# The last layer's expert rows: a list from one-hot products, gathers, and adds into the output

## The edit

The last layer's list is made as in the first layer: VectorE writes one-hot matrices for each token's tile (of 24) and lane (of 128), and 32 matmuls give, for each slot, the token number plus one and the share. GpSimd gathers each expert's 384 rows by that list from a plain copy of the normalized tokens in DRAM, which the boundary stage stores, two experts ahead. The residual with the bias, now added on VectorE, is stored into the output itself, the scaled rows are added there, and the final copy is gone, as are the zero-fill in the first layer, the second copy of the tokens and the small copies of owner and share. In both lists the one-hot lane matrix is now the stationary operand, so that the product comes out with slots on the partitions; the first layer's copy and transposition of the list fall away.

```diff
@@ -463,7 +455,7 @@
         core.deviation_ready.close(1)
 
 
...
@@ -1645,17 +1622,6 @@
             nc.gpsimd.memset(units_of[:, 0:4:3, :], 1.0)
             pool.drain()
             pool.sem_inc(S.zeros_ready.sem, 1)
-            if layer == 0:
-                nc.gpsimd.memset(zeros[:, :, :], 0.0).then_inc(S.zero_ready.sem, 1)
-                pool.wait_ge(S.zero_ready.sem, 1)
-                nc.gpsimd.tensor_copy(zeros[:, :, D], col(core, "spill")).then_inc(S.zero_ready.sem, 1)
-                S.zero_ready.close(2)
-                pool.wait_ge(S.zero_ready.sem, 2)
-                pool.wait_ge(S.weights_in.sem, 96)
-                for e in range(EXPERTS):
-                    pool.dma_start(rows[e * CAPACITY:(e + 1) * CAPACITY, :].rearrange("(r p) d -> p r d", p=P), zeros[:, :, :]
-                                   ).then_inc(S.rows_zero.sem, 16)
-                pool.wait_ge(S.rows_zero.sem, 16 * EXPERTS)
...
+    PART = 2 * IMAGES // 4
...
@@ -2141,6 +2121,13 @@
             nc.tensor.matmul(ps[0:SEQ, banks[1], 0:P], S.seqc[:, at3:at3 + SEQ], chosen, start=True, stop=True)
             nc.tensor.matmul(ps[0:SEQ, banks[1] + 1, 0:P], S.con[0:SEQ, CON["ones"][0]:CON["ones"][0] + SEQ], chosen,
                              start=True, stop=True).then_inc(S.product_ready.sem, 1)
+            for n in range(2 * IMAGES):
+                k, i = divmod(n, IMAGES)
+                if n % PART == 0:
+                    pe.wait_ge(S.lane_ready.sem, S.lane_ready.value(0, n // PART + 1))
+                last = nc.tensor.matmul(list_ps, in_lane[:, k, i, :], told[:, k, i, :, :].rearrange("p v t -> p (v t)"),
+                                        start=n == 0, stop=n == 2 * IMAGES - 1)
+            last.then_inc(S.list_made.sem, 1)
...
-
-            nc.vector.memset(before[:, 0, :], 0.0)
+            base = core.con[0:SEQ, CON["base"][0]:CON["base"][0] + EXPERTS]
+
+            nc.vector.tensor_copy(before[:, 0, :], base)
             nc.vector.tensor_copy(before[:, 1:, :], count[:, 0:IMAGES - 1, :])
             dve.drain()
             old, new = before, work
@@ -2214,26 +2202,49 @@
                                     before[:, :, :], ALU.add)
             nc.vector.tensor_tensor(second[:, :, :], second[:, :, :], first[:, :, :], ALU.subtract)
             dve.drain()
-            base = core.con[0:SEQ, CON["base"][0]:CON["base"][0] + EXPERTS].unsqueeze(1).broadcast_to(shape)
-            for k, chosen in enumerate((first, second)):
-                def picked(values, out):
-
-                    nc.vector.tensor_tensor(work[:, :, :], chosen[:, :, :], values, ALU.mult)
-                    dve.drain()
-                    nc.vector.tensor_reduce(out, work[:, :, :], AX.X, ALU.add)
-                    dve.drain()
-                picked(ranks[:, :, :], top[:, 0, :])
-                picked(base, top[:, 1, :])
-                picked(lv, top[:, 2, :])
-
-                nc.vector.tensor_scalar(top[:, 3, :], top[:, 0, :], float(CAPACITY), DROPPED, ALU.is_ge, ALU.mult)
-                nc.vector.scalar_tensor_tensor(shares[k], top[:, 0, :], float(CAPACITY), top[:, 2, :],
-                                               ALU.is_lt, ALU.mult)
-                nc.vector.tensor_tensor(top[:, 4, :], top[:, 0, :], top[:, 1, :], ALU.add)
-                dve.drain()
-                nc.vector.tensor_tensor(slots[:, k, :], top[:, 4, :], top[:, 3, :], ALU.add)
-                dve.drain()
-                dve.sem_inc(S.slots_ready.sem, 1)
+            nc.vector.scalar_tensor_tensor(work[:, :, :], ranks[:, :, :], -float(CAPACITY),
+                                           base.unsqueeze(1).broadcast_to(shape), ALU.add, ALU.is_ge)
+            dve.drain()
+            nc.vector.scalar_tensor_tensor(ranks[:, :, :], work[:, :, :], DROPPED, ranks[:, :, :], ALU.mult, ALU.add)
+            dve.drain()
+            nc.vector.tensor_tensor(cand[:, :, :], first[:, :, :], ranks[:, :, :], ALU.mult)
+            nc.vector.tensor_tensor(work[:, :, :], second[:, :, :], ranks[:, :, :], ALU.mult)
+            dve.drain()
+            nc.vector.tensor_reduce(at[:, 0, :], cand[:, :, :], AX.X, ALU.add)
+            nc.vector.tensor_reduce(at[:, 1, :], work[:, :, :], AX.X, ALU.add)
+            dve.drain()
+            nc.vector.tensor_scalar(tile[:, :, :], at[:, :, :], 1.0 / P, -63.5 / P, ALU.mult, ALU.add)
+            dve.drain()
+            nc.vector.tensor_scalar(tile[:, :, :], tile[:, :, :], ROUND, ROUND, ALU.add, ALU.subtract)
+            dve.drain()
+            nc.vector.scalar_tensor_tensor(lane[:, :, :], tile[:, :, :], -float(P), at[:, :, :], ALU.mult, ALU.add)
+            lanes = CON["lane"][0]
+            wide = [SEQ, 2, IMAGES, COLS]
+            nc.vector.tensor_tensor(in_tile, core.con[0:SEQ, lanes:lanes + COLS].unsqueeze(1).unsqueeze(1).broadcast_to(wide),
+                                    tile[:, :, :].unsqueeze(3).broadcast_to(wide), ALU.is_equal)
+            dve.drain()
+            token = col(core, "place", SEQ)[:, 0:IMAGES]
+            nc.vector.tensor_tensor(told[:, :, :, 0, :], in_tile, token.unsqueeze(1).unsqueeze(3).broadcast_to(wide), ALU.mult)
+            nc.vector.tensor_tensor(told[:, :, :, 1, :], in_tile, top[:, 0:2, :].unsqueeze(3).broadcast_to(wide), ALU.mult)
+            part = [SEQ, PART, P]
+            for n in range(4):
+                k, i = divmod(n * PART, IMAGES)
+                nc.vector.tensor_tensor(in_lane[:, k, i:i + PART, :], core.con[0:SEQ, lanes:lanes + P].unsqueeze(1).broadcast_to(part),
+                                        lane[:, k, i:i + PART].unsqueeze(2).broadcast_to(part), ALU.is_equal)
+                dve.drain()
+                dve.sem_inc(S.lane_ready.sem, 1)
+            nc.vector.tensor_tensor(S.h[:, :, :], S.h[:, :, :], row(core, "b3", SEQ).unsqueeze(1).broadcast_to([SEQ, IMAGES, D]),
+                                    ALU.add).then_inc(S.h_ready.sem, 1)
+
...
+            nc.vector.tensor_copy(listed[:, :, :], list_ps.rearrange("p (v t) -> p v t", v=2))
+            dve.drain()
+            nc.vector.tensor_scalar(source[:, :], listed[:, 0, :], 1.0, 1.0, ALU.max, ALU.subtract)
+            nc.vector.tensor_scalar(moved[:, :], listed[:, 0, :], 0.5, NOWHERE, ALU.is_lt, ALU.mult)
+            dve.drain()
+            nc.vector.scalar_tensor_tensor(target[:, :], moved[:, :], -1.0, listed[:, 0, :], ALU.add, ALU.add)
+            dve.drain()
+            dve.sem_inc(S.list_ready.sem, 1)
             return
...
@@ -2422,8 +2435,7 @@
     logits_ps = ps[0:SEQ, 1, :]
     before_ps = ps[0:SEQ, 2, 0:P]
     count_ps = ps[0:SEQ, 3, 0:P]
-    list_ps = ps[0:2 * COLS, 4, 0:P]
...
@@ -2489,11 +2501,9 @@
                 k, i = divmod(n, IMAGES)
                 if n % (2 * IMAGES // QUARTERS) == 0:
                     pe.wait_ge(S.lane_ready.sem, n // (2 * IMAGES // QUARTERS) + 1)
-                last = nc.tensor.matmul(list_ps, told[:, k, i, :, :].rearrange("p v t -> p (v t)"), in_lane[:, k, i, :],
+                last = nc.tensor.matmul(list_ps, in_lane[:, k, i, :], told[:, k, i, :, :].rearrange("p v t -> p (v t)"),
                                         start=n == 0, stop=n == 2 * IMAGES - 1)
             last.then_inc(S.list_made.sem, 1)
-            pe.wait_ge(S.list_copied.sem, 1)
-            nc.tensor.transpose(turned_ps, by_tile, ident[0:2 * COLS, 0:2 * COLS]).then_inc(S.list_made.sem, 1)
 
             pe.wait_ge(S.owner_ready.sem, 1)
...
@@ -2653,9 +2663,7 @@
                 dve.sem_inc(S.lane_ready.sem, 1)
 
             dve.wait_ge(S.list_made.sem, 1)
-            nc.vector.tensor_copy(by_tile, list_ps).then_inc(S.list_copied.sem, 1)
-            dve.wait_ge(S.list_made.sem, 2)
-            nc.vector.tensor_copy(listed[:, :, :], turned_ps.rearrange("p (v t) -> p v t", v=2))
+            nc.vector.tensor_copy(listed[:, :, :], list_ps.rearrange("p (v t) -> p v t", v=2))
             dve.drain()
...
-            sp.dma_start(total[0:TOKENS, :].rearrange("(i s) d -> s i d", s=SEQ), S.h[:, :, :]).then_inc(S.stored.sem, 16)
+            sp.dma_start(final.rearrange("(i s) d -> s i d", s=SEQ), S.h[:, :, :]).then_inc(S.stored.sem, 16)
             for e in range(1, EXPERTS):
                 load_weights(e, 0)
-                load_rows(e)
                 load_weights(e, 1)
+            sp.wait_ge(S.stored.sem, 16)
             sp.wait_ge(S.y_out.sem, S.y_out.value(EXPERTS - 1, 16 * CR))
-            sp.dma_start(final, total[0:TOKENS, :]).then_inc(S.stored.sem, 16)
-            sp.wait_ge(S.stored.sem, 32)
 
         @block.tensor
         def _(pe):
             w1 = halves[0][:, :, :].rearrange("p h (k n) -> p h k n", k=DK)
             w2 = halves[1][:, :, :].rearrange("p h (k n) -> p h k n", k=HK)
             def transposes(e, k):
-                pe.wait_ge(S.xb_in.sem, S.xb_in.value(e, 16))
+                pe.wait_ge(S.xb_in.sem, S.xb_in.value(e, 16 * CR))
 
                 pe.wait_ge(S.xb_ready.sem, S.xb_ready.value(e, k))
...
@@ -2839,7 +2843,6 @@
```

(138 more changed lines are left out.)

18 lines of the change are left out of this document (removed).

## What the kernel has to compute

```python
def _L3_ffn_ref(x, w_router, w1, w2, bias):
    ...
    capacity = int(CAPACITY_FACTOR * TOP_K * T / E)
    scores = jax.nn.softmax(xf @ w_router, axis=-1)
    expert_weights, top_experts = jax.lax.top_k(scores, TOP_K)
    ...
    order = jnp.argsort(flat_e, stable=True)
    ...
    offsets = jnp.arange(N) - starts[bin_ids]
    valid = offsets < capacity
    slot = jnp.where(valid, bin_ids * capacity + offsets, E * capacity)
    src = order // TOP_K
    xb = jnp.zeros((E * capacity + 1, hs), x.dtype).at[slot].set(xf[src])
    xb = xb[:-1].reshape(E, capacity, hs)
    h = jax.nn.gelu(jnp.einsum('ech,ehf->ecf', xb, w1))
    y = jnp.einsum('ecf,efh->ech', h, w2).reshape(E * capacity, hs)
    yv = jnp.where(valid[:, None], y[jnp.minimum(slot, E * capacity - 1)], 0.0)
    out = jnp.zeros((T, hs), x.dtype).at[src].add(flat_w[order][:, None] * yv)
    return out.reshape(sl, bs, hs) + bias
...
    h = h + _L3_ffn_ref(_layernorm(h, axis=-1), L3_ffn_w_router, L3_ffn_w1, L3_ffn_w2, L3_ffn_bias)
    return h
```

## Where the time went without the edit

| | |
|---|---|
| median of 3 runs | 1554.03 us (1552.34 to 1554.61) |
| the profiled execution | 1556.68 us, span 1554.9 us |
| PE busy | 1131.2 us (73%) |
| DVE busy | 853.9 us (55%) |
| ACT busy | 535.2 us (34%) |
| POOL busy | 203.9 us (13%) |
| the last block, from its first issue to the span's end | 1313.90 to 1554.9 us |

### Its profile

The page is one execution under the profiler, slowest core; times in us unless marked ns, Lnnn a source line. Parts: engine busy times, 40 slices in busy tenths (PEclk is TensorE's granted clock), DMA queues, the critical chain, the costliest instruction groups (busy, mean ns, idle before and its releaser), DMA issues. The chain is left out here.

```text
span 1554.9 us, 20576 instructions
## 1 busy us (share of the span) xinstructions
PE 1131.2 (73%) x7471; PEld 723.4 (47%) x7471; DVE 853.9 (55%) x1727; ACT 535.2 (34%) x945; POOL 203.9 (13%) x207
## 2 busy tenths in 40 slices
PE   6888765896388569309698988779958776039995
PEld 5454434464244345105354544545534443039995
DVE  4566665362756465782644644450256875337773
ACT  0654422232256535743222322332143423013331
POOL 0200000564100000000011211100000000552222
PEclk9788976898599879759668999869968996559998
DMA  5200018222200000000000000010000001135553
GB/s 184 82 1 1 2 42 338 67 77 72 54 1 2 1 0 1 0 0 16 1 1 0 0 0 0 6 50 21 0 1 1 1 1 55 44 115 153 158 160 65
DMA packets 24762, 68.96 MB, mean 44 GB/s; under 512 B 3680, under 2 KB 16200, under 8 KB 21920
## 3 DMA queue, kind: packets, MB, share of 16 engines
q1 hardware_dynamic: 14896, 47.52, 9.0%
q0 software_dynamic: 8864, 16.18, 4.3%
q10 hardware_dynamic: 912, 4.06, 0.8%
HBM read 52.44 MB, written 18.32 MB: 46 GB/s over the span
## 5 line engine op out<-in xcount | busy, mean ns | idle before, releaser
L2837 ACT ACTIVATE gelu_out<-ps 128x768 f32<-128x768 f32 x32 | 26.0, 813 | 163.1 <-PE ps L265 154.1
L3017 PE MATMUL ps<-gate_act,downT 128*128 128x384 f32 x96 | 33.0, 508 | 65.5 <-DVE gate_act L3187 65.5
L1484 DVE RECIPROCAL recip<-ps 128x96 f32<-128x96 f32 x64 | 48.4, 756 | 55.2 <-PE ps L1417 52.4
L350 PE MATMUL ps<-con,xn 96*128 96x96 f32 x192 | 32.6, 370 | 58.6 <-DVE xn L418 58.6
L1390 PE MATMUL ps<-wide,stat 64*96 64x384 f32 x256 | 65.1, 589 | 12.6 <-ACT wide L1598 10.0
L383 DVE TENSOR_TENSOR h<-ps,h 96x256 f32<-96x256 f32 x96 | 37.3, 393 | 65.0 <-PE ps L342 65.0
L708 PEld LDWEIGHTS ps<-vals,weights 96*96 96x96 f32 x512 | 54.5, 189 | 29.3 <-DVEq L934 15.1
L3009 PE MATMUL ps<-xT,yT 128*128 128x384 f32 x192 | 63.7, 495 | 4.7 <-DVE xT L3112 4.7
L708 PE MATMUL ps<-vals,weights 96*96 96x64 f32 x512 | 58.7, 277 | 7.4 <-DVEq L934 7.2
L2701 POOL DMA_INDIRECT xT<-rows,source x31 | 33.4, 1076 | 230.4 <-DVEq L2667 219.3
L2452 PE MATMUL ps<-expert_raw,x_turned 128*128 x124 | 60.5, 612 | 0.0
(11 more groups left out here) (383 smaller groups left out, 2832.5 us busy)
## 6 DMA issues: line engine op xcount, KB each, us to landing
w_raw<-in_moe SPq DMA_DIRECT2D x16, 1024.0 KB, 5.1
expert_raw<-in_moe SPq DMA_DIRECT2D x8, 768.0 KB, 7.8
xb<-zeros POOLq DMA_DIRECT2D x8, 387.0 KB, 5.8
rows_in<-xb SPq DMA_DIRECT2D x8, 387.0 KB, 5.8
late_w<-in_att SPq DMA_DIRECT2D x1, 3072.0 KB, 26.2
rows_back<-made SPq DMA_DIRECT2D x8, 384.0 KB, 8.6
raw_w<-in_raw SPq DMA_DIRECT2D x1, 2304.0 KB, 16.8
expert_w<-in_moe SPq DMA_DIRECT2D x1, 2048.0 KB, 9.3
```

Of the source, the lines that this page charges most:

```text
L350: last = nc.tensor.transpose(forth[i % RING][:, m, :], xn[:, i % XN, m * P:(m + 1) * P], ident[0:SEQ, 0:SEQ])
L1484: nc.vector.reciprocal(recip[:, :], made[:, 1, :])
L3017: last = nc.tensor.matmul(ps[:, 2 * c + m, 0:CT], downT[:, k, m * P:(m + 1) * P], gate[:, k, c * CT:(c + 1) * CT], start=k == 0, stop=k == ...
```

## A guess before measuring

The prediction took the 56 us from routing to the first expert product as wholly on the path, and the expert loop as bound by TensorE; 1554 - 32.5 (that stretch) - 6.5 (end) - 1 (loop) = 1514 us, range 1505 to 1521.

## Measured

Change in run time: -1.4%.

The changed kernel takes 1532.14 us (median of 4 runs, 1529.56 to 1533.57), the kernel before 1553.89 us (4 runs, 1552.34 to 1554.61): a ratio of 0.9859, with a 95% interval of 0.9847 to 0.9872. It is 21.75 us faster. The forecast was 1514 us, 1505 to 1521: the direction was right, and the gain was a little over half of what was forecast.

What follows compares the result with a forecast made beforehand.

Steps and rivals of the forecast that it cites:

- The gain on that stretch: Last layer, routing to first expert product: that product starts at 1355 us instead of 1387.72, 32 to 33 us gained.
- The start of the lane matrices: Last layer's list: choice ends near 1329 us, three wide products of about 1 us follow, matrices start near 1331.5.
- The product: List's matmuls, priced by the first layer's 64 passes: 9.93 us, mostly overlapped with the matrices; list ready near 1345 us.
- The issue of the gathers: GpSimd, last layer: with the list ready near 1345 us, three gathers end their issue near 1350 us.
- The landing: First expert's gathered rows: issue ends near 1350 us, rows land near 1351.5 us.
- The turning of the rows: Between the rows' landing and the first expert product: 3.5 us as before, with the product at 1355 us.
- The end: After the last scatter's issue (until 1545.8 us): the copy to the output is gone, 6.5 us gained.
- The step that failed: Kernel's end: the last scatter lands some 2 us after its issue; the rest of the 1554.9 us span is the copy.
- The first layer: First layer's list: the lost transposition saves about 0.8 us, while wider weight loads may cost as much.
- The loop of the experts: Last layer's expert loop: stays bound by TensorE, with perhaps 1 us less for the small copies.
- The zero-fill: First layer: the zero-fill runs beside other work; no gain was counted for it in the sum.
- The other side: Expert loop: gathers wait behind scatters, some 6 us exposed for each of seven experts, 1556 us; chance of slower 0.03.

## Review

### Why the prediction was right in direction and too large

**The main cause was named rightly.** The prediction said that nothing is computed between routing and the first expert product, and that the scatters on GpSimd lie on the path in full. That is so: with 16 of the 32 scatters left out of the kernel before, it took 1534.6 us, 19.6 us less by the ratio of the runs, which is 16 times the 1.22 us of one scatter. The change takes all 32 off the path and puts a list and three gathers there; between the last layer's normalization and the first expert product that is worth 22.48 us in the profiled executions, whose spans differ by 23.40 us (the medians by 21.75 us); all else, gains and losses, nearly cancels.

**The gain on that stretch was forecast at 32.5 us, 10 us too much.** The mechanism held; five terms of the new path were sized too small:

- The start of the lane matrices, 3.4 us. The prediction took the last selection in the chain of waits (1331.39 us) for the end of both selections, and let the new routing end earlier than that. It was the end of the first: the second ran on to 1335 us behind the first scatters, off the path. Measured on the scale of the kernel before, the matrices started at 1334.9 us, not 1331.5. The timeline of the kernel before shows the slots of both selections, and the first scatter between them:

```profile
1332.16 0.17 DVE L2234 TENSOR_TENSOR slots<-top 96x16 uint32<-96x16 f32 x1
...
1333.35 1.16 POOL L2913 DMA_INDIRECT xb<-late_w,slots  x1 [189.46 <-DVEq L2235]
...
1335.01 0.17 DVE L2234 TENSOR_TENSOR slots<-top 96x16 uint32<-96x16 f32 x1
```

- The product, 2.6 us. The prediction took 9.93 us, with a copy and a transposition behind it, from the first layer's product as it was before; turned round, with nothing behind it to copy or turn, it took 13.9 us, and from the start of the matrices the list was ready after 16.1 us and not 13.5. The reason is the granted clock and not the wider weight loads: at 0.50 the passes of both forms come every 0.21 us. With 128 columns streamed, the clock rose to full after about 6 us; with 48 or 64 it stayed at 0.50 throughout. With the product of before put back in both lists, the products took 10.07 and 10.26 us and the kernel 1522.62 us, against 1532.14 us for the changed kernel.
- The issue of the gathers, 1 us. Beside VectorE's split of the weights the first two took 1.57 and 1.83 us; with that split moved ahead of the wait for the list, all three took 1.00 to 1.25 us.
- The landing, 2.3 us. The prediction had 1.5 us. It took 3.84 us; with the load of the next expert's weights held back until the rows were there, 2.10 us.
- The turning of the rows, 1 us. The 3.5 us of the prediction were read from a place where the first transposition was hidden behind a copy that waited for GpSimd; on the new path it is exposed, and the turning took 4.5 us.

**The end was forecast at 6.5 us and brought 4.64.** With only the adds into the output put into the kernel before, 4.2 us were gained. The step that failed let the program end some 2 us after the issue of the last add (which from its own figures, 1545.8 and 1554.9 us, would even make 7.1 us and not 6.5). In the changed kernel the last issue lasts from 1525.56 to 1527.12 us, such an add lands 4.6 us after its issue starts (median), and the span ends at 1531.5 us, 4.4 us after the issue ended.

**The first layer was forecast even and lost 3.6 us**, by the same product at the low clock. With the product of before put back, 3.3 us of it came back. The prediction did name wider weight loads as a possible cost, but sized them as the transposition that was saved, and they were not what acted.

**The loop of the experts gained 2.5 us where 1 was forecast.** An expert takes 18.6 us instead of 18.95. In the kernel before, each expert's chain of waits left TensorE for ScalarE, VectorE and the two small copies and came back; in the changed kernel it stays on TensorE from the third expert on. That the copies' absence did it was argued from the chains and not tried by itself.

**About 4 us were lost between the first layer and the last block, for which the prediction had no term, and whether the change brought them is open.** Most of it lies in the last layer's attention, whose program the change leaves as it was: in the profiled executions one stretch of it took 25.6 us at a granted clock of 0.87, and 22.5 us at 1.00 before. Of three profiled executions with the changed product in the first list two had the lower clock and one had not; of five with the product of before none had it. These 4 us and the 3.6 us of the first layer, less 1.4 us by which that list was reached sooner, are the 6.25 us lost ahead of the last block's normalization.

**The zero-fill cost nothing that a trace shows.** Behind the first layer's attention ScalarE's table load came at 215.9 to 219.0 us in four kernels that have the fill, and at 217.0 to 218.9 us in four that have not.

**The other side did not come.** The prediction's way to a slower kernel, gathers standing in line behind scatters, needed the rows of an expert to come after the adds before it. GpSimd was busier in an expert's turn (12.38 us of 18.6 instead of 4.65 of 18.9), but TensorE never waited for rows after the first expert.

### What to carry to other kernels

A serial row of indirect transfers on one engine between two stages is worth replacing even by a list that costs 16 us to make (here the exchange brought 22.5 us), but price the new path term by term where it will stand: a duration that was measured beside idle neighbours, or behind something that hid it, will not be the one that is paid. Turning a product round is not free even if its work is the same; look at the granted clock in its windows, in both forms. And when a wait disappears, look for what was hidden behind it: the bias moved alone brought nothing, as nearly all of its 5.4 us went to a slower issue, a slower load and a transposition that came into view.

### What the runs showed of the hardware

- One product, two clocks. 64 passes that stream 128 columns over 48 or 64 stationary ones were granted 1.00 after about 6 us at 0.50; 64 passes that stream 48 or 64 columns over 128 stationary ones stayed at 0.50 for all of 13.9 us, in both lists of the changed kernel and of its variants with the later load and with the earlier split. The Trainium skill, page "TensorE: Matmul & The Clock Gate", section "LDWEIGHTS (loading the stationary operand)", says that a load's time follows its columns. The single loads agree in direction: 333 ns (median) with 128 columns, at most 203 ns with 48 at the low clock. The pace of the passes does not show it: one every 0.21 us at 0.50 either way.
- GpSimd's issue of an indirect transfer can be held up by VectorE, and VectorE by GpSimd. A scatter's issue of 1.52 us became 4.92 us beside an addition of 4.42 us on VectorE and the copy of 1.22 us behind it; a copy of 0.16 us on VectorE took 5.56 us and ended with the last of GpSimd's additions. The Trainium skill, page "SBUF — State Buffer", section "SBUF: two separate sides", says that the two engines share a pair of ports as an exclusive lock, which VectorE takes in a two-port mode or, against GpSimd work that reads SBUF, with two inputs there. That each engine was held up by the other agrees with a lock; the page names two-port work alone as what keeps GpSimd from writing a transfer's descriptors, and here an addition with two inputs did, for the issue was still unfinished when the copy began. By the page the lock is held for one instruction; here VectorE did not get in between the four separate additions that were still to come.
- A megabyte of weights moved beside three gathers of 128 rows made their landing, from the end of the last issue, 3.84 us instead of 2.10.
